# Order of the weight matrices and context rows at the start of the context stage

**Trace summary.** The page is one execution under the profiler, slowest core; times in us unless marked ns, Lnnn a source line. Parts: engine busy times, 40 slices in busy tenths (PEclk is TensorE's granted clock), DMA queues, the critical chain, the costliest instruction groups (busy, mean ns, idle before and its releaser), DMA issues. The chain is left out here.

```text
span 1618.6 us, 26820 instructions
## 1 busy us (share of the span) xinstructions
PE 1417.9 (88%) x9991; PEld 852.8 (53%) x9991; DVE 1124.4 (69%) x1457; ACT 949.5 (59%) x1440; POOL 518.7 (32%) x411
## 2 busy tenths in 40 slices
PE   4999997999973984879999999999785999999996
PEld 3555453455542442425776777674232666666653
DVE  4788866568765886667788878875676876556551
ACT  5788752445442873516777777776433866666550
POOL 0122210000030316227999999997510000000000
PEclk7999998999975995968999999999896999999998
DMA  6689761000029339600534435352462966666640
GB/s 234 222 269 297 249 246 59 1 1 1 1 74 354 100 112 205 152 26 14 108 80 90 95 78 106 64 168 55 147 210 92 329 202 229 234 208 205 212 136 24
DMA packets 161652, 230.18 MB, mean 142 GB/s; under 512 B 46173, under 2 KB 79072, under 8 KB 160521
## 3 DMA queue, kind: packets, MB, share of 16 engines
q1 hardware_dynamic: 155704, 202.61, 42.1%
q0 software_dynamic: 5840, 26.14, 4.8%
HBM read 169.62 MB, written 52.59 MB: 137 GB/s over the span
## 5 line engine op out<-in xcount | busy, mean ns | idle before, releaser
L1775 POOL TENSOR_TENSOR t_low<-t_e 128x1024 bf16<-128x1024 f32 x185 | 365.0, 2001 | 49.9 <-ACT t_e L1822 49.9
L1860 DVE TENSOR_REDUCE t_nmax<-t_psM 128x1 f32<-128x1024 f32 x256 | 309.8, 1222 | 75.4 <-PE t_psM L1943 73.5
L1822 ACT ACTIVATE t_e<-t_psE 128x512 f32<-128x512 f32 x512 | 277.9, 595 | 106.1 <-PE t_psE L1965 98.9
L1943 PE MATMUL t_psM<-kst,qst 96*64 96x512 bf16 x1024 | 189.9, 408 | 13.3 <-DVE t_nmax L1860 7.0
L2460 PE MATMUL e_psG<-late_flat,e_w1p 128*128 (+1 forms) x1536 | 172.7, 275 | 16.2 <-DVE e_hT L2404 11.5
L1965 PE MATMUL t_psE<-qst,kst 99*64 99x512 bf16 x1024 | 182.5, 388 | 1.2
L2460 PEld LDWEIGHTS e_psG<-late_flat,e_w1p 128*128 128x128 bf16 x1536 | 151.4, 99 | 37.8 <-DVE e_hT L2404 9.2
L1979 PE MATMUL t_psO<-t_e,vst 128*33 128x512 bf16 x768 | 163.9, 391 | 3.7 <-POOL t_low L1775 3.7
L2475 PE MATMUL e_psO<-e_w2p,e_hT 128*128 128x512 bf16 x768 | 167.1, 379 | 0.0
L1943 PEld LDWEIGHTS t_psM<-kst,qst 96*64 96x64 bf16 x1024 | 89.2, 113 | 77.1 <-DVE t_nmax L1860 35.0
L2475 PEld LDWEIGHTS e_psO<-e_w2p,e_hT 128*128 128x128 bf16 x768 | 75.1, 98 | 89.0
(11 more groups left out here) (281 smaller groups left out, 2374.7 us busy)
## 6 DMA issues: line engine op xcount, KB each, us to landing
piece<-in_L_ffn_w SPq DMA_DIRECT2D x32, 1024.0 KB, 13.9
xres<-in_L_ffn_w SPq DMA_DIRECT2D x32, 1024.0 KB, 14.9
wT<-ternary POOLq DMA_DIRECT2D x8, 1536.0 KB, 24.0
kst<-keys SPq DMA_DIRECT2D x96, 128.0 KB, 3.6
c_rows<-in_ctx SPq DMA_DIRECT2D x8, 1024.0 KB, 10.3
xres<-in_L_ffn_wg SPq DMA_DIRECT2D x8, 1024.0 KB, 7.5
xres<-in_L_ffn_wu SPq DMA_DIRECT2D x8, 1024.0 KB, 7.0
xres<-in_L_ffn_wd SPq DMA_DIRECT2D x8, 1024.0 KB, 6.3
```

What stands on the lines that cost most here:

```text
L1775: nc.gpsimd.tensor_tensor(low[:, low_slot(h, u), :, :], e32[:, slot(h, u), :, :], upper(h, u), ALU.subtract).then_inc(lo_pool, 1)
L1822: nc.scalar.activation(e32[:, slot(h, u), i, :], psE[:, i, :], ACT.Exp, scale=SC).then_inc(expd, 1)
L1860: nc.vector.tensor_reduce(nmax[:, h // G % 2, h % G, u:u + 1], banks_of(place_of_max(b, m)).rearrange("p a t -> p (a t)"), AX_X, ALU.max, ...
L1943: last = nc.tensor.matmul(banks_of(place_of_max(b, m))[side * SIDE:(side + 1) * SIDE, i, :], qst[0:KR, g, h % G, s0:s0 + SIDE], kst[0:KR, ...
```

**Old kernel.**

| | us |
|---|---|
| median of 3 runs | 1614.79 |
| lowest, highest | 1614.68, 1621.8 |
| the profiled execution | 1620.28 |
| its span | 1618.6 |
| TensorE busy in the span | 1417.9 (88%) |
| VectorE busy | 1124.4 (69%) |
| ScalarE busy | 949.5 (59%) |
| matmuls of key products, line 358, 384 of them | 89.3 |
| matmuls of value products, line 361, 384 of them | 87.1 |

**Computes.**

```python
# ctx_2048: (4, 1024, 512) f32; Wk, Wv: (512, 512) f32
K = key_value @ Wk.T + bk
V = key_value @ Wv.T + bv            # bv is added later in the kernel
# for each of 24 matrices w of the first mixture:
s = 1.0 / jnp.clip(jnp.mean(jnp.abs(w)), EPS, None)
wq = jnp.clip(jnp.round(w * s), -1.0, 1.0) / s
```

**Modification.** Slot 1 is filled first with the first context block instead of the value weights, and the value weights come second into slot 0. Positions 1 and 2 of the list of blocks thus change their contents (`content`). Only positions 0 and 1 are split, turned and copied ahead of the first product; position 2 (the value weights) is split there too, but turned in two pairs of tiles ahead of the second and third product. Block 3 is split at the first four steps and turned at the fifth to eighth; block 4 is split at the fifth to eighth. The first product waits for five copies (counting one given in advance) on either engine, the first value product for seven. The wait for the bias moves from ahead of the first split to ahead of the first evacuation. The load of block 3 now comes ahead of those of the first three mixture matrices, that of block 5 at step 4 rather than 0.

```diff
         def turned_at(s):
             q, n = divmod(s, 8)
-            return (q + 3, n) if n < QD and q + 3 < NQ + 2 else None
+            if q == 0:
+                return [(3, n - QD)] if n >= QD else [(2, 2 * n - 2), (2, 2 * n - 1)] if n in (1, 2) else []
+            return [(q + 3, n)] if n < QD and q + 3 < NQ + 2 else []
         def split_at(s):
             q, n = divmod(s, 8)
+            if q == 0:
+                return (3, n) if n < QD else (4, n - QD)
             return (q + 4, n - 2) if 0 <= n - 2 < QD and q + 4 < NQ + 2 else None
...
                 load(0, 0, wk.rearrange("(u p) d -> p u d", p=P))
-                load(1, 1, wv.rearrange("(u p) d -> p u d", p=P))
+                load(1, 1, ctx_v[0:1].rearrange("o p u d -> p (o u) d"))
...
-                load_ctx(2, 0)
+                sp.wait_ge(lo_done, QD)
+                load(2, 0, wv.rearrange("(u p) d -> p u d", p=P))
+                load_ctx(3, 1)
                 for i in range(3):
                     load_weights(i)
-                load_ctx(3, 1)
                 load_ctx(4, 0)
                 for s in range(8 * NQ):
-                    if s % 8 == 0 and s // 8 + 5 < NQ + 2:
+                    if s == QD or s >= 8 and s % 8 == 0 and s // 8 + 5 < NQ + 2:
                         load_ctx(s // 8 + 5, (s // 8 + 5) % 2)
...
+            def content(j):
+                return {1: 2, 2: 1}.get(j, j)
...
                     act.wait_ge(gemm_done, s + 1)
+                    if s == 0:
+                        act.wait_ge(bias_loaded, 16)
...
                 act.sem_inc(even_copied, 1)
-                act.wait_ge(bias_loaded, 16)
-                for u in range(QD):
-                    split(0, u)
-                for j in range(3):
+                for j in range(2):
                     for u in range(QD):
-                        split(j + 1, u)
+                        split(j, u)
+                for j in range(2):
                     for u in (0, 2):
                         copy(j, u)
+                for u in range(QD):
+                    split(2, u)
...
                 def gemm(q, n):
-                    if n == 0:
-                        pe.wait_ge(even_copied, 2 * q + 7)
-                        pe.wait_ge(odd_copied, 2 * q + 7)
+                    if n == 0 or n == QD and q == 0:
+                        copies = 2 * q + 7 if q or n else 5
+                        pe.wait_ge(even_copied, copies)
+                        pe.wait_ge(odd_copied, copies)
...
-                for j in range(3):
+                for j in range(2):
                     for u in range(QD):
                         prepare(j, u)
```

More of the change, by code:

```diff
@@ L177, in _ @@
                     sp.wait_ge(stored[r], 16 * len(range(r, 8 * NQ, OR)))
+            def content(j):
+                return {1: 2, 2: 1}.get(j, j)
             def split_views(j, par, u):
-                t = (j + 6) * QD + u if isinstance(j, int) and j < 2 else (j - 2) * QD + u
+                j = content(j)
+                t = (j + 6) * QD + u if j < 2 else (j - 2) * QD + u
                 return ctxN(t)[:, 0, :], ctxN(t)[:, 1, :]
@@ L199, in turned @@
                 v = psT[:, i, :, :]
-                return v.rearrange("p k (h d) -> p k h d", h=HG) if j == 1 else v
+                return v.rearrange("p k (h d) -> p k h d", h=HG) if content(j) == 1 else v
             @block.scalar
@@ L250, in _ @@
                         s = 8 * q + n
[L251 to L254, removed]
+                        for j, u in turned_at(s):
+                            if u % 2 == 0:
+                                if j == NQ + 1:
+                                    act.wait_ge(abs_done, NW)
+                                copy(j, u)
                         if (h := half_at(s)) is not None:
@@ L279, in evacuate @@
                     dve.wait_ge(hi_out, s + 1)
+                    if s == 0:
+                        dve.wait_ge(bias_loaded, 16)
                     if n < QD:
@@ L310, in _ @@
                 dve.sem_inc(lo_out, 4)
-                dve.wait_ge(bias_loaded, 16)
-                for u in range(QD):
-                    split(0, u)
-                for j in range(3):
+                for j in range(2):
                     for u in range(QD):
-                        split(j + 1, u)
+                        split(j, u)
+                for j in range(2):
                     for u in (1, 3):
                         copy(j, u)
+                for u in range(QD):
+                    split(2, u)
                 for q in range(NQ):
                     for n in range(8):
[L321 to L324, removed]
+                        for j, u in turned_at(8 * q + n):
+                            if u % 2 == 1:
+                                if j == NQ + 1:
+                                    dve.wait_ge(abs_done, NW)
+                                copy(j, u)
                         evacuate(q, n)
@@ L388, in _ @@
                         s = 8 * q + n
-                        if t := turned_at(s):
+                        for t in turned_at(s):
                             prepare(*t)
```

**Effect.** New time over old: 0.9952, so close to no change.

| | before | changed |
|---|---|---|
| median, us | 1616.62 (6 runs) | 1609.60 (6 runs) |
| lowest to highest, us | 1614.13 to 1621.80 | 1608.41 to 1610.48 |
| span of the profiled execution, us | 1618.6 | 1606.7 |
| first product starts, us | 35.63 | 20.15 |
| tenth product starts, us | 67.56 | 58.20 |

The ratio of the changed kernel to the one before is 0.9952 with a 95% interval of 0.9933 to 0.997: 7.0 us or 0.43% less by medians (0.48% by the ratio), where 10.0 us were forecast. The kernel before has a median of 1616.62 us here and not the 1614.79 us that the forecast started from, so its range of 1601.0 to 1609.0 us, 5.8 to 13.8 us less, is to be read from there. The two profiled spans differ by 11.9 us, more than the medians; the last experiment is about that.

What follows compares the result with a forecast made beforehand. It took TensorE to hold the context stage, with no product running in the first 36 us. The start's gain of 15.0 us less 2.6 and 2.4 us gave 10.0 us, so 1614.8 - 10.0 = 1604.8 us, range 1601.0 to 1609.0.

Steps and rivals of the forecast that it cites:

- Start of the first product: Front of the context stage: the first product would start at 20.6 us instead of 35.63, a gain of 15.0 us.
- The new order alone: Front of the context stage: without the value weights' work ahead, the first product would start at 22.2 us.
- The wait for the bias: Ahead of the first split: ScalarE stood 1.57 us for the bias, so moving the wait takes 22.2 to 20.6 us.
- No wait for the value weights: At the second product's place: value weights are loaded some 10 us ahead, so no wait is counted.
- More tiles to turn between the products: During the first eight products: eight tiles turned instead of four, at 0.61 us each and gaps, costing about 2.6 us.
- Delays by the copies and a later ternary chain: Up to the sixth product: 2.42 us value copies delay evacuations, row splits and the ternary chain, costing 2 to 3 us.
- Net lead once both kernels run evenly: Context stage after the start: 15.0 us gained less 2.6 and 2.4 us given back, 10.0 us net.
- All that is won at the start reaches the end, as TensorE holds the stage: Whole context stage: TensorE, busy 28.54 of 30 us, holds it, so the start's gain less moved work reaches its end.
- The way to a slower kernel, half clock over eight products: First eight products: waits on large copies keep the clock low, losing 13.2 us, about 1618 us; chance of slower 0.03.
- The chances: Whole kernel time: 0.72 for faster by over 0.5%, 0.25 for within 0.5%, 0.03 for slower.

Runs made afterwards that it cites:

- the last experiment: The kernel before, unchanged, run again for a second trace: one execution, 1614.93 us, span 1613.1 us; another single execution beside it took 1619.95 us.
- the first trace of before: Profiled execution of the unchanged kernel before in the first comparison: span 1618.6 us, where the median of 6 runs was 1616.62 us.
- the second trace of before: A later single execution of the unchanged kernel before: 1614.93 us, span 1613.1 us.
- all seven traces: Two of the kernel before, two of the changed kernel, one each with block 3 turned a step earlier, the bias wait alone moved, and the order alone changed.

**Why the prediction was right in its direction and too large.**

The main cause of the gain is that the first product of the context stage starts 15.5 us earlier (20.15 against 35.63 us), and the main reason that only 7.0 us of it are measured is what the products up to the tenth give back, 7.3 us of a lead of 16.7 at the second, above all one wait that the forecast did not see.

- **Start of the first product, forecast 20.6 us.** It was 20.15 us; this step held, in one part by luck. The new order alone was forecast to bring the first product 13.4 us forward; run by itself it brought it from 35.63 to 21.89 us, 13.7 us, and the kernel took 5.5 us less. The wait for the bias was priced at the 1.6 us that the trace showed as idle time. But ScalarE's table load of 1.28 us ran under that wait, and the first split, at 9.60 us with the wait, began at 6.61 us without it, 3.0 us earlier. Moved alone, the wait brought the first weight load of the first product forward by all of these 3.0 us (35.52 to 32.52 us) and the time down by 3.6 us (0.998, interval 0.9969 to 0.9991). On top of the new order it brought 1.5 us (21.64 to 20.12 us), near the forecast's 1.6, as ScalarE then stood 0.99 us for the first context rows, which the forecast did not have either.
- **No wait for the value weights.** This held: their splits began at 19.38 us without idle time ahead of them.
- **More tiles to turn between the products, forecast 2.6 us.** From the second to the eighth product the lead fell from 16.7 to 13.9 us, 2.8 us, all waits on the large copies of value weights included.
- **Delays by the copies and a later ternary chain, forecast 2 to 3 us, about the sixth product.** This is the step that failed, in place and in size. The copies cost little: TensorE stood 0.94 us for the first of them. The loss came at the ninth product: VectorE copied the last odd tile of the second context block only behind three ternary passes, at 52.26 us. TensorE stood 2.67 us, and the product then ran in 4.42 us instead of 2.75 because the clock had been at 1.2 GHz for a part of it. Together they are 4.3 us, and the lead fell from 13.9 us at the eighth product to 9.4 at the tenth. With that block turned one step earlier both were gone, the kernel was 4.0 us further at the tenth evacuation, and the median was 1605.98 us, 11.7 us under the kernel before, where the changed kernel beside it was 6.9 us under. The forecast looked for the delay within the first eight products and did not ask what the first product of the next block needs.
- **Net lead once both kernels run evenly, forecast 10.0 us.** By the first trace of before it was 9.4 us at the tenth product. In it are 1.2 us from the first to the second product, since the first no longer ran at half clock (4.40 us, then 2.75), which the forecast left out of its sum: 15.5 + 1.2 - 2.8 - 4.5 = 9.4. By the second trace of before, whose first product took 3.20 us, it was 8.1 us at the tenth evacuation.
- **All that is won at the start reaches the end, as TensorE holds the stage.** Only roughly so. Between the 17th and 49th evacuation ScalarE waits for mixture matrices for 5 to 16 us, and the length of that part goes from 112.4 to 118.8 us with it, at the whole clock in all seven traces, and in the same kernel too: the kernel before ended the stage at 256.7 us in one run and at 249.8 in another, the changed one at 244.2 and 246.2 us. This is one part of why the first two profiled spans differed by 11.9 us and the medians by 7.0: the first trace of before had 12.6 us of such waits and the changed one 7.2, and the profiled execution of before lay 3.7 us above its median, that of the changed kernel 1.2 us below. By the means of two traces each the stage ended 8.0 us earlier. What remains between the 8.1 to 9.4 us at the tenth product and the 7.0 us is within this spread and is not assigned. That matrix landings are the cause of the spread is read from seven traces; no kernel was run with the loads changed.
- **The way to a slower kernel, half clock over eight products.** It did not happen at the start: the granted clock was whole from 20 to 50 us. In a small way it was right, as the clock did fall after the one long wait.
- **The chances, 0.72 for over 0.5% faster and 0.25 for within 0.5%.** The measured 0.48% falls just within the less likely of the two, and its interval, 0.30% to 0.67%, takes in both.

**What to carry to other kernels.**

When a block is prepared later to bring the first product forward, check for each later block which engine's list holds its last copy, and what long step stands ahead of it there: here one step earlier in the list was worth 4.0 us at the tenth evacuation. Look at when what a wait is for lands, at what runs under the wait (here a table load) and at the loads behind it, not at its idle time alone. And before a difference of some microseconds between two traces is explained, take a second trace of the old kernel: here its context stage alone moved by 6.9 us.

**What the runs showed of the hardware.**

- A stand of TensorE of 2.67 us, behind 30 us at the whole clock, was followed by a stretch at half clock, and a product of 12 matmuls took 4.42 us instead of 2.75. With the new order and the wait for the bias back in its place, a stand of 2.49 us was followed by a product of 4.13 us, and one of 2.97 us by a granted clock of 0.57 from 32 to 36 us. In the kernel with the second context block turned a step earlier there was no such stand, and the clock was whole from 20 to 58 us. But the length of a stand does not decide it alone: later in the changed kernel one of 2.69 us, behind some 9 us at the whole clock, was followed by no fall:

```profile
272.77 1.07 PE L705 MATMUL a_psP<-ident,a_ppair 128*128 128x128 bf16 x16 [2.69 <-DVE a_ppair L592]
```

```profile
273.00:280.00 7.00, 7.00 (x52) 3.82 (x49) 4.30 (x6) 4.15 (x6) 0.00 (x0) 1.00 0.00 0
```

- With two waits ahead of ScalarE's first instruction, for rows and for the bias, its table load began behind the first of them, at 6.75 us; with one wait it began ahead of it, at 0.88 us.
- Loads of the same kernel land differently from run to run: ScalarE's waits for matrices in the middle of the stage were 12.6 us in one run of the kernel before and 5.2 us in another, and the stage followed.
